# Early plane loads, a longer batch opening, and idle matrix products at stage openings in a two-layer transformer kernel

## What was changed

The loads of the two planes and of the keys move from the cross phase to the end of the SyncE program of expert 0, behind a wait for the scatters. The opening of batches 1 to 3 is stretched: the combination with plane 0 and plane 1 sits in two steps, what follows comes one or two steps later, and the three splits go from VectorE to GpSimd. `spin` issues fp32 products of 128x128 by 128x512 whose result nobody reads: 3 (front 0) or 6 (front 1) before the first transposes of the front phase and 2 behind them, 4 at the start of each expert phase, 9 at the start of the cross phase once the first combination is done.

```diff
+def spin(nc, g, ps, n):
+    for _ in range(n):
+        nc.tensor.matmul(ps[:], g["con"][:, C_ID:C_ID + P], g["con"][:, 0:4 * P], start=True, stop=True)
...
@@ front_phase, tensor
+            pe.wait_ge(means, TS)
+            spin(nc, g, psW, 3 if lay.n == 0 else 6)
             turn_rows(0)
+            spin(nc, g, psW, 2)
             keys(0, 0)
...
@@ expert_phase, sync
+            sp.wait_ge(back, 16 * NSLOT)
             if lay.n == 0:
+                for b in range(NB):
+                    for k in range(2):
+                        row = k * NB * S + b * S
+                        sp.dma_start(g["planes"][k][:, b * TS:(b + 1) * TS, :],
+                                     g["ys_dram"][0][row:row + S, :].rearrange("(t p) d -> p t d", p=P)).then_inc(got[k][b], 16)
+                    sp.dma_start(g["keys"][:, b], g["keys_dram"][b]).then_inc(g["keys_in"][b], 16)
                 return
-            sp.wait_ge(back, 16 * NSLOT)
...
@@ expert_phase, tensor
+            spin(nc, g, psD[1], 4)
             turn_rows(0)
...
@@ cross_phase, sync
             sp.dma_start(tok, g["ctx_tok_in"]).then_inc(loaded, 16)
-            for b in range(NB):
-                sp.dma_start(keys[:, b], g["keys_dram"][b]).then_inc(keys_in[b], 16)
-            sp.wait_ge(g["back"][0], 16 * NSLOT)
-            for b in range(NB):
-                for k in range(2):
-                    row = k * NB * S + b * S
-                    sp.dma_start(planes[k][:, tiles_of(b), :],
-                                 g["ys_dram"][0][row:row + S, :].rearrange("(t p) d -> p t d", p=P)).then_inc(got[k][b], 16)
             load_pieces(sp, g, 1)
...
@@ cross_phase, gpsimd
-                if opening(k, 1):
-                    power(opening(k, 1))
-                for i in range(2):
-                    if opening(k, 2 + i):
-                        spread_queries(opening(k, 2 + i), i)
+                if opening(k, 3):
+                    power(opening(k, 3))
+                if opening(k, 4):
+                    spread_queries(opening(k, 4), 0)
+                    split_queries(opening(k, 4), 0)
+                if opening(k, 5):
+                    split_queries(opening(k, 5), 1)
+                    spread_queries(opening(k, 5), 1)
+                    split_queries(opening(k, 5), 2)
...
@@ cross_phase, vector
-                if opening(k, 0):
-                    combine(opening(k, 0))
-                if opening(k, 1):
-                    row_moments(opening(k, 1))
-                if opening(k, 2):
-                    row_scales(opening(k, 2))
-                    normalize(opening(k, 2))
-                    split_high(opening(k, 2))
+                for i in range(2):
+                    if opening(k, 1 + i):
+                        combine(opening(k, 1 + i), i, i + 1)
                 if opening(k, 3):
-                    split_queries(opening(k, 3))
+                    row_moments(opening(k, 3))
+                if opening(k, 4):
+                    row_scales(opening(k, 4))
+                    normalize(opening(k, 4))
+                    split_high(opening(k, 4))
...
@@ cross_phase, tensor
             pe.wait_ge(ident_ok, 1)
+            pe.wait_ge(mixed, 1)
+            spin(nc, g, bank[7], 9)
```

More of the change, by code:

```diff
@@ L1365, in cross_phase @@
     pT = [scratch(f"x_pT{i}", [P, TS, 2, 2 * S]) for i in range(4)]
-    keys = scratch("x_keys", [P, NB * XKV * S // 2]).bitcast(BF16).rearrange("p (b h t) -> p b h t", b=NB, h=XKV)
+    keys, keys_in, planes = g["keys"], g["keys_in"], g["planes"]
     high = scratch("x_high", [P, NT * D // 2]).bitcast(BF16).rearrange("p (t d) -> p t d", t=NT)
@@ L1378, in cross_phase @@
     scale = scratch("x_scale", [P, 3, NT])
-    planes = [g["planes"][:, k * NT * D:(k + 1) * NT * D].rearrange("p (t d) -> p t d", t=NT) for k in range(2)]
     loaded = sem("x_loaded")
-    keys_in = [sem(f"x_keys_in{b}") for b in range(NB)]
     got = g["got"]
@@ L1444, in power, with split_queries @@
                 nc.gpsimd.tensor_tensor(scale[:, 1, tiles_of(b)], scale[:, 0, tiles_of(b)], con[:, C_HALF:C_HALF + TS], ALU.pow).then_inc(powed, 1)
+            def split_queries(b, i):
+                xb, tiles = xn[:, tiles_of(b), :], tiles_of(b)
+                pool.wait_ge(split, 4 * b + 1 + i)
+                if i == 0:
+                    nc.gpsimd.tensor_tensor(xb, xb, high[:, tiles], ALU.subtract).then_inc(split, 1)
+                elif i == 1:
+                    nc.gpsimd.tensor_copy(mid[:, tiles], xb).then_inc(split, 1)
+                else:
+                    nc.gpsimd.tensor_tensor(xq[:, tiles, :, 5 * XD:6 * XD].rearrange("p t h c -> p (t h) c"),
+                                            xb.rearrange("p t (h c) -> p (t h) c", c=XD),
+                                            mid[:, tiles].rearrange("p t (h c) -> p (t h) c", c=XD),
+                                            ALU.subtract).then_inc(split, 1)
             def spread_queries(b, i):
@@ L1476, in _, with combine @@
                     split_maxima(*at)
-                if opening(k, 1):
-                    power(opening(k, 1))
-                for i in range(2):
-                    if opening(k, 2 + i):
-                        spread_queries(opening(k, 2 + i), i)
+                if opening(k, 3):
[7 more added lines that the diff above has]
+                    split_queries(opening(k, 5), 2)
         @block.vector
         def _(dve):
-            def combine(b):
-                for k in range(2):
+            def combine(b, first, end):
+                for k in range(first, end):
                     dve.wait_ge(got[k][b], 16)
@@ L1517, in split_high, with split_first @@
                 nc.vector.tensor_copy(high[:, tiles_of(b)], xn[:, tiles_of(b), :]).then_inc(split, 1)
[L1519 to L1528, removed]
+            def split_first():
+                xb, tiles = xn[:, 0:TS, :], tiles_of(0)
+                dve.wait_ge(normed, TS)
+                dve.wait_ge(split, 1)
+                nc.vector.tensor_tensor(xb, xb, high[:, tiles], ALU.subtract).then_inc(split, 1)
+                dve.wait_ge(split, 2)
+                nc.vector.tensor_copy(mid[:, tiles], xb).then_inc(split, 1)
+                dve.wait_ge(split, 3)
+                nc.vector.tensor_tensor(xq[:, tiles, :, 5 * XD:6 * XD].rearrange("p t h c -> p (t h) c"),
                                         xb.rearrange("p t (h c) -> p (t h) c", c=XD),
-                                        mid[:, tiles_of(b)].rearrange("p t (h c) -> p (t h) c", c=XD),
+                                        mid[:, tiles].rearrange("p t (h c) -> p (t h) c", c=XD),
                                         ALU.subtract).then_inc(split, 1)
@@ L1567, in _ @@
             nc.vector.tensor_copy(ident, con[:, C_ID:C_ID + P]).then_inc(ident_ok, 1)
-            combine(0)
+            combine(0, 0, 2)
             row_moments(0)
@@ L1571, in _ @@
             normalize(0)
-            split_queries(0)
+            split_first()
             dve.wait_ge(loaded, 16)
@@ L1768, in program @@
             "sent": [sem(f"sent{n}") for n in range(2)],
+            "keys_in": [sem(f"keys_in{b}") for b in range(NB)],
             "back": [sem(f"back{n}") for n in range(2)],
@@ L1820, in program @@
             if n == 0:
+                g["planes"] = [at(f"x_planes{k}", [P, NT, D], k * NT * D * 4) for k in range(2)]
+                g["keys"] = at("x_keys", [P, NB, XKV, S], HI_O, BF16)
                 g["ctx_t"] = at("g_ctxT", [CD, NB * S], HI_O)
@@ L1824, in program @@
             else:
-                g["planes"] = at("x_planes", [P, 2 * NT * D], 0)
                 g["xn"] = at("x_xn", [P, NT, D], 2 * NT * D * 4)
-                fenced(HI_O, cross_phase)
+                fenced(W_END_AT, cross_phase)
             fenced(W_END_AT, front_phase, lay, give_back=(n == 0))
```

## The computation

```
x: (4, 256, 256)   ctx_512: (4, 256, 64)
x = x + L0_xattn(ctx, layernorm(x))      # learned graph mixed with layernorm(x)
x = x + L0_ffn(layernorm(x))             # attention, 16 heads, then 8 experts, top 2, F = 512
x = x + L1_xattn(layernorm(x), ctx, ctx) # 32 query heads of 8, 8 key heads: softmax(q k^T) v
x = x + L1_ffn(layernorm(x))             # attention, 32 heads, then 8 experts, top 2, F = 1024
# moe: out[token] = sum over the 2 chosen experts of prob * down(act(x @ w1) * (x @ w3))
```

## Where the time went without the edit

| what | value |
|---|---|
| time, median of 3 runs | 1278.33 us (1277.94 to 1278.52) |
| profiled execution, its own time | 1275.28 us, span 1273.5 us |
| busy: PE / VectorE / ScalarE / GpSimd | 1090.3 / 704.4 / 626.2 / 409.8 us |
| mean granted clock of TensorE | 0.938 |
| last scatter of expert 0 issued | 479.36 us |
| keys issues (4) | 483.38 us, 1.85 us in all |
| the three splits of a batch on VectorE | 0.69, 0.43 and 0.69 us |
| score maxima on VectorE (L1539) | 128, from 503.3 to 630.3 us |
| granted clock 500 to 530 us | 0.50 |
| front 1: VectorE done with cross; clock 648 to 664 us | 647.03 us; 0.50 |
| front 1: first projection product | 657.54 us |
| granted clock 984 to 996 us (opening of expert 1) | 0.50 |
| granted clock 332 to 344 us (opening of expert 0) | 0.50 |

### Its profile

One profiled execution on the slowest core, in us unless ns is written; L12 is line 12 of the kernel. 1 busy time (PEld: TensorE's weight loads), 2 busy tenths in 40 slices (PEclk: granted clock), 3 DMA queues, 4 the chain that ended last, 5 costly groups with the idle time before them and its releaser, 6 DMA issues. The chain is left out here.

```text
span 1273.5 us, 21717 instructions
## 1 busy us (share of the span) xinstructions
PE 1090.3 (86%) x6440; PEld 755.2 (59%) x6440; DVE 704.4 (55%) x2497; ACT 626.2 (49%) x1797; POOL 409.8 (32%) x599
## 2 busy tenths in 40 slices
PE   3569889898399991888958999999995899999994
PEld 2458778796266560333336777777774566666652
DVE  5899988673224544798755547455553123332333
ACT  6235545554244331787956677676773332222221
POOL 3274555543200232443207344344443100000132
PEclk9989999999699995698979999999998899999997
DMA  9970000004281218000000000000014524040013
GB/s 321 291 212 2 1 18 1 18 17 199 62 312 54 102 64 315 4 1 1 1 1 1 2 2 19 1 5 14 2 43 190 169 126 197 2 191 9 17 46 133
DMA packets 38640, 100.77 MB, mean 79 GB/s; under 512 B 3008, under 2 KB 31488, under 8 KB 35840
## 3 DMA queue, kind: packets, MB, share of 16 engines
q1 hardware_dynamic: 34784, 89.13, 20.0%
q0 software_dynamic: 3744, 10.24, 2.3%
HBM read 67.03 MB, written 32.33 MB: 78 GB/s over the span
## 5 line engine op out<-in xcount | busy, mean ns | idle before, releaser
L1245 PE MATMUL bank<-ring,e_xsT 128*128 x552 | 263.1, 599 | 0.8 <-ACT e_xsT L1286 0.4
L587 ACT ACTIVATE a_p<-a_p,a_nmax 128x128 f32<-128x128 f32 (+1 forms) x384 | 170.1, 444 | 168.3 <-DVE a_nmax L955 168.0
L736 POOL TENSOR_TENSOR a_p<-a_p,a_rinv 128x256 f32<-128x256 f32 x192 | 154.9, 828 | 241.7 <-DVE a_rinv L963 241.3
L1319 DVE TENSOR_TENSOR e_hid<-e_up,bank 128x256 f32<-128x256 f32 x138 | 58.1, 421 | 238.5 <-ACT e_up L1293 180.0
L1293 ACT ACTIVATE e_up<-bank 128x256 f32<-128x256 f32 x138 | 53.0, 384 | 267.5 <-PE bank L1245 267.4
L1219 POOL DMA_INDIRECT ys<-rows,e_home x46 | 44.2, 961 | 362.0 <-DVE rows L1328 361.1
L1245 PEld LDWEIGHTS bank<-ring,e_xsT 128*128 128x128 f32 x552 | 105.0, 192 | 77.1 <-issue 70.4
L955 DVE CUSTOM_DVE_ANT_0 a_p<-bank,con 128x128 f32<-128x128 f32 (+1 forms) x384 | 115.8, 353 | 47.9 <-issue 47.5
L426 PE MATMUL bank<-a_yb,whi_qkv 128*128 128x256 f32 x640 | 134.7, 307 | 8.3 <-DVE a_yb L915 4.6
L1264 PE MATMUL bank<-ring,e_hidT 128*128 x552 | 141.8, 380 | 0.0
L426 PEld LDWEIGHTS bank<-a_yb,whi_qkv 128*128 128x128 f32 x640 | 102.9, 195 | 33.0 <-issue 23.3
(11 more groups left out here) (209 smaller groups left out, 1934.5 us busy)
## 6 DMA issues: line engine op xcount, KB each, us to landing
ring<-wm SPq DMA_DIRECT2D x6, 6144.0 KB, 18.2
xs<-g_zero SPq DMA_DIRECT2D x2, 9252.0 KB, 62.1
wraw<-wa SPq DMA_DIRECT2D x10, 1024.0 KB, 12.7
rows<-xs SPq DMA_DIRECT2D x46, 128.5 KB, 2.1
k_rep<-ctx_rep SPq DMA_DIRECT2D x4, 1024.0 KB, 5.1
keys<-k_part SPq DMA_DIRECT2D x4, 512.0 KB, 2.6
x_keys<-keys SPq DMA_DIRECT2D x4, 512.0 KB, 6.3
x_planes<-ys SPq DMA_DIRECT2D x8, 256.0 KB, 7.6
```

Source lines behind the costliest of these rows:

```text
L587: nc.scalar.activation(p, p, ACT.Exp, scale=-1.0, bias=nmax[u % 3][:, k:k + 1], accum_out=total[u % 3][:, k:k + 1]).then_inc(expd, 1)
L736: nc.gpsimd.tensor_tensor(p, p, r[:, :, k:k + 1].to_broadcast([P, 2, n]), ALU.mult).then_inc(p_ok, 1)
L1245: mm = nc.tensor.matmul(psH[s % 2][:], xsT[:, t, k, :], ring[:, bass.ds(w, 2 * CF)], start=(k == 0), stop=(k == KB - 1))
```

## Timing with the edit

Run time stayed within half a per cent, down by 0.21%.

| | before | after |
|---|---|---|
| time, median of 17 runs each | 1278.36 us (1275.98 to 1281.10) | 1275.26 us (1272.53 to 1278.69) |
| ratio | | 0.9979, 95% interval 0.9969 to 0.9989 |
| profiled execution, its own time (span) | 1275.28 us (1273.5) | 1276.39 us (1274.6) |
| mean granted clock of TensorE | 0.938 | 0.947 |

The change gains 0.21%, which is 2.7 us of 1278 (1.4 to 4.0), where 9 us were forecast. Runs of one kernel spread over 5 to 6 us, and the two profiled executions happen to lie the other way round, so a span is not compared with a span here; the traces are compared stage by stage, and several of them where a stage spreads.

The account below looks back on a forecast made before the run. Bound taken: stage openings, where TensorE waits for a chain on other engines, and the cross stage, where VectorE and TensorE take turns. Terms +0.5 +2.5 -4 -3 -1 -4 = -9 us gave 1269 us, range 1262 to 1277.

Parts of the forecast that it names:

- the second front phase: Second front phase: six and two idle products fit into the wait, about 7 us of half clock work shrinks: -3 us.
- The three splits go to GpSimd, which has room: Cross stage, stretched opening: three openings lose 1.8 us each on VectorE and the combination is spread: -4 us.
- The clock's 4 us in the cross stage: Cross stage: after the idle products, steps up to about 530 us run at full clock: -4 us.
- The delay by the nine products: Cross stage opening: nine idle products take some 10 us against 7.7 us until the first transpose: +2.5 us.
- The expert openings: Start of each expert phase: half clock start shortened, though four products delay it by 2 us: -0.5 us each.
- The early loads: Before the cross stage: barrier near 490 us, memset and cast exposed, first combination at 493 to 495 us: about +0.5 us.
- The strongest way to a slower kernel: Cross opening: clock never rises during nine products, 17 us; barrier stuck 1.5 us, other gains halved: about 1284 us; slower 0.07.

## Afterwards

### Why the forecast of nine microseconds came out at three

The kernel is faster, as forecast, and its 1275.26 us lies within the range of 1262 to 1277, but the gain is 2.7 us (ratio 0.9979, 0.9969 to 0.9989) and not 9. Most of it is one term, the second front phase, 2.3 us shorter with idle products in the mean of four traces each. The cross stage, from the last scatter before it to its last maxima, was forecast to gain 5 us and gained 0.6 (151.0 us against 151.6). The parts, each put alone into the kernel before, agree with the whole: early loads 0.9994, stretched opening 0.9986, idle products 1.0000, the product of the three 0.9980, though each has an interval of about 0.0012 to either side. Two steps of the prediction failed, both in the cross stage, and they are the main cause of what is missing.

- **"The three splits go to GpSimd, which has room" was wrong.** GpSimd had the time but not the access. In the changed kernel a pair of VectorE's additions in SBUF, 0.37 us elsewhere, took 2.32 us in both openings looked at, because it stood behind GpSimd's copy (1.46 us) and the moved subtraction (1.15 us) that came right after it. The copy alone had held up one addition before the change too (1.34 us for the pair); the moved subtraction added the second block, 1.0 us. TensorE then idled for 2.87 us, against 1.88 and 2.26 before, and the clock fell: with the stretched opening alone it was at 0.50 for 6.8 us behind both gaps. With the stretched opening alone the kernel gained 0.14% (0.9975 to 0.9998); with the same stretched opening and the three splits left on VectorE it gained 0.37% (0.9948 to 0.9977), though VectorE had 1.8 us more to do in each opening. The stage from its first transposes to its last maxima went from 130.2 us to 129.9 with the splits on GpSimd and to 125.6 without. So the forecast of 4 us has its size by luck: it was put down to 1.8 us less work for VectorE in each opening, and the 4.7 us that the schedule can bring come without any of it, from spreading the steps alone. The row it leaned on, VectorE at 9.04 of 10 us from 605 to 615 us, has TensorE at 10.00 of 10 and lies behind the last opening; from the 25th unit to the last maxima the stage took 27.6 us in all eight traces. The Trainium skill says, in "SBUF — State Buffer", section "Who interferes with whom", that a VectorE instruction with two SBUF inputs contends with a GpSimd instruction that reads SBUF, over ports that are an exclusive lock. The same page, section "SBUF: two separate sides", has whichever starts first hold them for its whole instruction while the other fully blocks. The trace agrees: each of the two additions took 1.2 us and ended 0.1 us behind GpSimd's instruction.
- **The clock's 4 us in the cross stage were not there.** The prediction had the steps up to about 530 us at full clock, took TensorE and VectorE as neither full at half clock, and expected a higher clock to close the gaps. The granted clock was back at 0.50 from 509 us, in steps in which TensorE waits for VectorE. And while it was up, it gave little: with the idle products alone the first unit took 4.11 us at full clock and 4.31 at half before, because VectorE's maxima and combination fill it. The eight first units gained about 1 us, with the products alone (31.6 against 32.6) and in the change beside the stretched opening alone (29.8 against 30.8). Further products in these steps lifted the clock from 0.54 to 0.80, and the units were no faster (34.1 us against 31.6 for eight); as those products take TensorE's time themselves, what a free full clock would be worth there stays open.
- **The delay by the nine products was right in kind and nearly in size.** 2.5 us were forecast; with the products alone the first transpose came 8.4 us behind the combination instead of 6.0, and in the change 9.4, where the clock rose later (the nine took 10.35 us against 9.62). The transpose did not start before the last of the nine was nearly through (503.79 against 503.95 us), so a product that is not needed holds up one that is. With five instead of nine and none in the expert phases, the kernel gained 0.23% (0.9965 to 0.9989) where all products together gained nothing (1.0000, 0.9987 to 1.0013); the two intervals just overlap, and which of the two cuts brought how much was not measured apart.
- **The second front phase was sized nearly right.** 3 us were forecast. The phase took 337.2 to 339.2 us in four traces with the products and 339.5 to 342.0 in four without, in the mean 338.5 against 340.8, so 2.3 us. Eight products fit there into the time in which VectorE splits the weights: the first projection came 10.2 us into the phase with and without them, and the first scores followed after 3.7 us instead of 5.0 (4.3 in one of the four). The first front phase has five such products too, and the prediction had no term for it; from the start of the program to GpSimd's first instruction of the first expert phase it is 336.4 to 338.9 us with them and 336.3 to 337.7 without, so no effect shows.
- **The expert openings did not pay.** A gain of 0.5 us each was forecast. Four products take 6.70 us in the second expert phase of the change, since most of them run at half clock, and the first product with an expert's weights came 7.8 us in instead of 5.3, later by 2.5 us where the forecast had 2. The phase took 286.0 to 287.3 us with them and 285.7 to 286.6 without, about 0.5 us more in the mean of ranges that overlap; the first expert phase shows no difference (143.7 us against 143.9 to its last scatter).
- **The early loads were mis-sized by a term.** The prediction priced a plane's issue at 0.85 us, from a row in which the queue was behind the keys. The eight took 4.7 us, so 0.59 each, and the twelve issues 7.0 us instead of 8.6. The memset and the cast stood in the open for 3.5 us as forecast. The combination ended 0.9 to 1.2 us sooner after the last scatter, where 0.5 us later was forecast. The forecast's own 493 to 495 us held (494.44, behind a last scatter that came 0.6 us later than before), but it ended at 494.78 before the change, so these figures never made a delay; the timed ratio (0.9994, 0.9981 to 1.0007) is too wide to show that much. The Trainium skill's "SBUF — State Buffer", section "Who interferes with whom", has a cast among what can run in a two-port mode, and such an instruction blocked for the whole of a GpSimd instruction that issued first; here the cast of VectorE began 0.04 us behind a memset of 3.51 us and ended 0.08 us after it, before and after the change.

The strongest way to a slower kernel, a clock that never rises during the nine products, did not occur: they took 10.35 us and not 17.

What was not tried: the splits left on VectorE together with only the idle products that fit, the idle products of the front phases alone, and the moved splits on GpSimd at another place in the step, away from its copy.

### What to carry to other kernels

Before work is moved to GpSimd because it is idle, look for what VectorE does between two SBUF operands at that moment: the price is not the time on GpSimd but the block. Here one addition of 0.2 us behind one instruction of GpSimd went with a gap of 1.9 us on TensorE, and a second addition behind a second instruction made it 2.9 us and twice as long at half clock. Count idle products so that the last ends before the engine's own work is ready, at the half clock price for the first of them; here five fitted (2.9 us of gain), and with nine, and four more in each expert opening, no gain was left. And price a faster clock only where the engine is the one waited for: from one unit to the next, not from busy shares.

### What the runs showed of the hardware

- GpSimd and VectorE took turns instruction by instruction: of two additions one stood behind the copy, the next behind the subtraction (1.20 and 1.19 us against a median of 0.22).
- The clock fell from 1.00 to 0.50 near 509 us although TensorE had been busy for 3.17 of 5 us, with no pause over 0.9 us between its products before the fall (products alone); in the kernel before it rose near 532 us, after a stretch (525 to 530 us) in which TensorE was busy for 4.95 of 5 us.
- SyncE's issue of a 256 KB load of 256 rows took 0.44 us each for the first two and 0.73 for the last four in the same queue. The barrier fell behind the twelfth issue (489.84 us), while the last transfer landed at 497.84.
- The front phase of layer 1 took 339.5, 339.7, 341.9 and 342.0 us in four kernels whose code there is the same, so a single trace does not price a part of 2 us in it.
